# A two-layer attention kernel: half-width mask products, a shorter first front, and a tail that norms rows before it scatters them

**Profile.** How to read it: one execution, slowest core, us unless ns; L and a number is a source line. 1 busy time by engine, 2 the same in 40 slices (tenths; PEclk the granted TensorE clock), 3 DMA queues, 4 the chain that set the end, 5 groups by cost and what they waited for, 6 DMA issues and landing times.

```text
span 857.1 us, 17398 instructions
## 1 busy us (share of the span) xinstructions
PE 710.9 (83%) x6969; PEld 277.3 (32%) x6969; DVE 686.4 (80%) x1174; ACT 579.0 (68%) x1124; POOL 142.6 (17%) x298
## 2 busy tenths in 40 slices
PE   4867999999999876878578999999999999984473
PEld 3533334433443333433231222222222222323353
DVE  5588787779778654977789999999999999784556
ACT  1242777777776756766545999998989899894141
POOL 6223000000000224332341000000000000113402
PEclk9885999999999997989887999999999999998578
DMA  8591011101100000001830010110101000000001
GB/s 279 160 272 49 4 40 40 41 3 40 40 5 3 1 1 1 0 1 38 220 124 27 3 39 3 39 38 4 39 2 40 3 2 4 3 2 1 1 1 49
DMA packets 25549, 35.67 MB, mean 42 GB/s; under 512 B 5705, under 2 KB 12580, under 8 KB 25124
## 3 DMA queue, kind: packets, MB, share of 16 engines
q1 hardware_dynamic: 25468, 34.55, 14.6%
HBM read 20.52 MB, written 14.02 MB: 40 GB/s over the span
## 4 chain that ended last, share of the span: by engine, by line
PE 44%; DVE 35%; ACT 9%; POOL 5%; issue 4%; DMA 2%; SPq 0%; POOLq 0%; ACTq 0%; DVEq 0%
PE ps L1430 15%; DVE nmax L1076 13%; PE ps L1402 10%; DVE nmax_far L1076 10%; PE ps L1374 6%; ACT probs L812 4%; PE ps L1343 2%; POOL rstd L559 2%; DVE nmax_far L1079 2%; DMA X<-x_in 1%; ACT OS L801 1%; PE ps L1411 1%; DVE bn L971 1%; PE ps L1503 1%; PE ps L1382 1%
## 5 line engine op out<-in xcount | busy, mean ns | idle before, releaser
L812 ACT ACTIVATE probs<-ps 128x512 f32<-128x512 f32 (+1 forms) x832 | 437.9, 579 | 117.5 <-PE ps L1402 61.8
L1076 DVE TENSOR_REDUCE nmax<-ps 128x2 f32<-128x1024 f32 (+1 forms) x224 | 266.4, 1199 | 13.2 <-PE ps L1374 7.7
L1430 PE MATMUL ps<-probs,Vx 128*9 128x256 f32 x3328 | 248.7, 374 | 9.1 <-ACT OS L801 7.6
L1076 DVE TENSOR_REDUCE nmax_far<-ps 128x2 f32<-128x1024 f32 (+1 forms) x160 | 190.4, 1190 | 7.5 <-PE ps L1374 6.3
L1374 PE MATMUL ps<-TK,TQ 48*128 48x512 bf16 (+3 forms) x896 | 163.5, 376 | 33.3 <-DVE nmax L1076 14.4
L1402 PE MATMUL ps<-TQ,TK 51*128 51x512 bf16 (+3 forms) x896 | 160.7, 367 | 5.8 <-ACT probs L812 1.8
L1402 PEld LDWEIGHTS ps<-TQ,TK 51*128 51x128 bf16 x896 | 41.3, 93 | 165.9 <-ACT probs L812 150.2
L1430 PEld LDWEIGHTS ps<-probs,Vx 128*9 128x9 f32 x3328 | 51.7, 88 | 127.1 <-issue 64.6
L608 POOL TENSOR_TENSOR nmax<-nmax,zeros 128x16 bf16<-128x16 f32 x32 | 7.1, 222 | 468.0 <-DVE nmax L1084 405.0
L1374 PEld LDWEIGHTS ps<-TK,TQ 48*128 48x128 bf16 x896 | 43.1, 95 | 77.6 <-DVE nmax L1076 34.7
L559 POOL TENSOR_TENSOR rstd<-veps,neg_half 128x4 f32<-128x4 f32 x32 | 33.4, 1043 | 1.6
(11 more groups left out here) (229 smaller groups left out, 817.1 us busy)
## 6 DMA issues: line engine op xcount, KB each, us to landing
stack<-arena SPq DMA_DIRECT2D x8, 768.0 KB, 4.3
TQ<-stack SPq DMA_DIRECT2D x32, 192.0 KB, 3.6
TK<-stack SPq DMA_DIRECT2D x32, 192.0 KB, 4.6
stack<-arena SPq DMA_DIRECT2D x8, 512.0 KB, 4.5
stack<-arena SPq DMA_DIRECT2D x8, 256.0 KB, 2.3
arena<-down_in SPq DMA_DIRECT2D x1, 1536.0 KB, 9.3
X<-x_in SPq DMA_DIRECT2D x2, 512.0 KB, 8.0
TMP<-rope_in SPq DMA_DIRECT2D x1, 1024.0 KB, 13.7
```

Source lines behind the costliest of these rows:

```text
L812: act.activation(probs[:, s % 2, j, 0:width], ps[:, second_bank(L, n, s, j), 0:width], ACT.Exp, scale=SCALE).then_inc(exps, 1)
L1076: dve.tensor_reduce(dst[:, :, pairs[0]], ps[:, at:at + 2, 0:keys], AX.X, ALU.max, negate=True)\
L1430: ins = pe.matmul(ps[32 * j:32 * j + VW, VALUE_BANK, q0:q1], Vx[:, n, kt, j, :], probs[:, s % 2, j, off:off + q1 - q0], start=(first and p ...
```

**Timings so far.**

- median of three runs: 860.2 us
- the profiled execution's own time / its span: 858.88 us / 857.1 us
- mean granted TensorE clock: 0.929
- TensorE busy: 710.9 us (83%)
- VectorE busy: 686.4 us (80%)
- ScalarE busy: 579.0 us (68%)
- mask products of the first pass (L1382): 384, 32.4 us
- mask products of the second pass (L1411): 384, 30.8 us
- chain that ended last, by engine: TensorE 44%, VectorE 35%, ScalarE 9%, GpSimd 5%, issue 4%

**Task.**

```python
scores = jnp.where(causal[None, None], scores, -jnp.inf)      # layer 0 only
att = jax.nn.softmax(scores, axis=-1)
...
# the block behind layer 1: CAP = 64 rows of each batch, 16 heads, causal among the picked rows
# xs = picked rows; x2 = xs + attention(rmsnorm(xs)); xp = x2 + swiglu(rmsnorm(x2))
# the block's output is x with the picked rows replaced by xp; it is layer-normed and added to the stream
def _layernorm(x, axis=-1, eps=1e-05):
    m = jnp.mean(x, axis=axis, keepdims=True)
    v = jnp.var(x, axis=axis, keepdims=True)
    return (x - m) / jnp.sqrt(v + eps)
```

**Patch.**

1. `Plan`: the last eight of the 20 first-pass jobs of period 0 in layer 0 move behind its first second-pass steps (3, 3 and 2 of them at steps 0, 1 and 2). The jobs of period 1 then begin at step 2 (6, 3, 3, 3, 3, 2) in place of step 0.
2. Mask products: of the two halves of contracted rows, one masks only 64 of every 128 columns, and its product is cut to those.
3. The tail: the layer norm behind the last block is taken of the rows of its input (four chunks, on VectorE, GpSimd and ScalarE while the block is computed) and of the one tile `xp`, and the normed rows are then kept or scattered; the last stage is one addition for each chunk. Adding epsilon and the shift move from GpSimd to VectorE for the norms of the tail. In the small attention the mask enters PSUM by a product with the identity, the exponentials read PSUM, the copies of the turned probabilities move from ScalarE to VectorE, and the sums of the softmax come from a column of ones in the values.

The core of the diff:

```diff
+FIRST_OWN = (3, 3, 2)
+FIRST_AHEAD = (0, 0, 6, 3, 3, 3, 3, 2)
...
+            self.front -= sum(FIRST_OWN)
...
+        if self.causal and n == 0:
+            own = self.front + sum(FIRST_OWN[:i])
+            ahead = sum(FIRST_AHEAD[:i])
+            own = [(0, jj) for jj in range(own, own + sum(FIRST_OWN[i:i + 1]))]
+            ahead = [(1, jj) for jj in range(ahead, ahead + sum(FIRST_AHEAD[i:i + 1]))]
+            if own and ahead:
+                return own, ahead
+            jobs = own + ahead
+            return jobs[:(len(jobs) + 1) // 2], jobs[(len(jobs) + 1) // 2:]
...
-            return []
+            return [("max1", 0)] if n == 0 and i == len(FIRST_OWN) - 1 else []
...
-        if self.causal and i == 0 and n == 0:
-            rows.append(("max1", n))
...
+            def late_power(name, half, c):
+
+                t = late_tiles(name, c)
+                pool.wait_ge(sem("late_veps"), late(name, half, c))
+                pool.tensor_tensor(rstd[:, t], veps[:, t], neg_half[:, t], ALU.pow).then_inc(sem("late_rstd"), 1)
...
-            post("post2", True)
-            for b in range(B):
+            for half in range(2):
+                for c in range(2):
+                    inv_std("post2", half=half, c=c)
+            def keep_rows(b):
 
                 pool.wait_ge(sem("sel"), b + 1)
                 if b == 0:
 
                     pool.wait_ge(sem("pv1"), PLANS[1].n * NG)
+                else:
+                    pool.wait_ge(sem("qm"), 4)
                 for t in range(KT * b, KT * b + KT):
                     pool.tensor_scalar(FF["kept"][:, t, :], ident[:, :], FF["nsel"][:, t:t + 1], None, ALU.mult)\
                         .then_inc(sem("kept"), 1)
-            for i in range(2):
+            def rms(i):
 
                 pool.wait_ge(sem("ssq"), i + 1)
...
-            post("post3", False)
-
+
+            keep_rows(0)
+            for half in range(2):
+                for c in (2, 3):
+                    late_power("post2", half, c)
+            late_power("x", 0, 0)
+            late_power("x", 0, 1)
+            rms(0)
+            late_power("x", 0, 2)
+            late_power("x", 0, 3)
+            keep_rows(1)
+            rms(1)
+            late_power("xp", 0, 0)
...
+            def late_veps(name, half, c):
+                t = late_tiles(name, c)
+                dve.wait_ge(sem("norm_stats_a"), norms_before(name, half, c) + 1)
+                dve.tensor_scalar(veps[:, t], mv[:, t, 1], LN_EPS, None, ALU.add).then_inc(sem("late_veps"), 1)
+
+            def late_shift(name, half, c):
+                t = late_tiles(name, c)
+                dve.wait_ge(sem("late_rstd"), late(name, half, c))
+                dve.scalar_tensor_tensor(out=shift[:, t], in0=mv[:, t, 0], scalar=-1.0, in1=rstd[:, t],
+                                         op0=ALU.mult, op1=ALU.mult).then_inc(sem("late_shift"), 1)
...
-                    branch_moments(1, 2)
-                    branch_moments(1, 3)
+                    for c in (2, 3):
+                        branch_moments(1, c)
+                        late_veps("post2", 0, c)
+                    for c in (2, 3):
+                        late_shift("post2", 0, c)
                 elif step == "residual":
-                    residual("post2", 2)
-                    residual("post2", 3)
-                    second_moments("post2", 2)
-                    second_moments("post2", 3)
+                    for c in (2, 3):
+                        residual("post2", c)
+                        second_moments("post2", c)
+                        late_veps("post2", 1, c)
+                    for c in (2, 3):
+                        late_shift("post2", 1, c)
+                elif step[0] == "x":
+                    c = int(step[1])
+                    if step[2:] == "shift":
+                        late_shift("x", 0, c)
+                    else:
+                        moments("x", 0, c, lambda c, t: XN[:, TC * c + t, :])
+                        late_veps("x", 0, c)
+                elif step == "rows":
+                    st = sem("norm_bn_a")
+                    dve.wait_ge(sem("ffn_xp"), 1)
+                    dve.bn_stats(bn[:, 0, :], FF["xp"]).then_inc(st, 1)
+                    dve.wait_ge(st, TC * norms_before("xp", 0, 0) + 1)
+                    dve.bn_aggr(mv[:, 0, :], bn[:, 0, :]).then_inc(sem("norm_stats_a"), 1)
+                    late_veps("xp", 0, 0)
+                    dve.wait_ge(sem("late_rstd"), late("xp", 0, 0))
+                    dve.tensor_scalar(FF["xp"], FF["xp"], mv[:, 0, 0:1], rstd[:, 0:1], ALU.subtract, ALU.mult)\
+                        .then_inc(sem("xp"), 1)
...
-                moments("post3", 0, c, last_tile)
-            for c in range(CHUNKS):
-                if c < 2:
-                    norm("post3", 0, c, last_tile, TMP)
-                residual("post3", c)
+                dve.tensor_tensor(X[:, t, :], X[:, t, :], bank(LAST_BANK[c]).rearrange("p (t c) -> p t c", t=TC), ALU.add)\
+                    .then_inc(sem("x_added_a"), 1)
...
-                    for x in range(2 if masked else 0):
+                    for x in (1, 0) if masked else ():
                         for e in range(2):
                             rows = slice(64 * e, 64 * e + 64)
                             o = ps[:, at + e, 0:len(pairs) * keys].rearrange("p (r k) -> p r k", r=len(pairs))
-                            ins = pe.matmul(o[:, :, keys - P:keys], half_bf[rows, x, 0:P],
-                                            half_bf[rows, x, P:2 * P].unsqueeze(1).to_broadcast([64, len(pairs), P]),
-                                            start=False, stop=(x == 1), skip_group_check=True)
+                            m = half_bf[rows, x, P + 64 * x:2 * P].unsqueeze(1)
+                            ins = pe.matmul(o[:, :, keys - P + 64 * x:keys], half_bf[rows, x, 0:P],
+                                            m.to_broadcast([64, len(pairs), P - 64 * x]),
+                                            start=False, stop=(x == 0), skip_group_check=True)
...
-                            ins = pe.matmul(ps[:, second_bank(L, n, s, 2 * pair + e), 0:P * blocks],
-                                            half_bf[rows, x, 0:P], half_bf[rows, x, 2 * P:(2 + blocks) * P],
-                                            start=False, stop=(x == 1), skip_group_check=True)
+                            o = ps[:, second_bank(L, n, s, 2 * pair + e), 0:P * blocks]
+                            m = half_bf[rows, x, 2 * P:(2 + blocks) * P]
+                            if x == 0:
+                                o, m = (v.rearrange("p (b q) -> p b q", b=blocks)[:, :, 0:64] for v in (o, m))
+                            ins = pe.matmul(o, half_bf[rows, x, 0:P], m, start=False, stop=(x == 1),
+                                            skip_group_check=True)
...
-LAST_BANK = (0, 3, 7, 2)
+LAST_BANK = (4, 6, 5, 7)
...
+    dve.memset(f["v"][:, :, DH], 1.0).then_inc(sem("v_ones"), 1)
+    post2("x0")
+    post2("x1")
...
+        if i == 0:
+            post2("x0shift")
+            post2("x1shift")
+            post2("x2")
...
+    post2("x2shift")
+    post2("x3")
+
+    dve.wait_ge(sem("ffn_copied"), FFN_COPIES.index("qT") + 1)
     for c in range(4):
         hs = slice(4 * c, 4 * c + 4)
         dve.tensor_tensor(f["qm"][:, hs], f["qT"].unsqueeze(1).to_broadcast([P, 4, P]),
                           f["headmask"][:, hs].unsqueeze(2).to_broadcast([P, 4, P]), ALU.mult)\
             .then_inc(sem("qm"), 1)
+    post2("x3shift")
 
     for c in range(4):
         hs = slice(4 * c, 4 * c + 4)
         dve.wait_ge(sem("s_ps"), c + 1)
-        link(dve.tensor_tensor(f["s"][:, hs], bank(c).rearrange("p (h k) -> p h k", h=4),
-                               f["mask2"].unsqueeze(1).to_broadcast([P, 4, P]), ALU.add))
-        link(dve.tensor_reduce(f["smax"][:, hs], f["s"][:, hs], AX.X, ALU.max, negate=True))
+        link(dve.tensor_reduce(f["smax"][:, hs], bank(c).rearrange("p (h k) -> p h k", h=4), AX.X, ALU.max,
+                               negate=True))
         dve.tensor_scalar(f["sbias"][:, hs], f["smax"][:, hs], SCALE, None, ALU.mult).then_inc(sem("s_max"), 1)
     for c in range(4):
-        hs = slice(4 * c, 4 * c + 4)
-        dve.wait_ge(sem("s_exp"), c + 1)
-        link(dve.tensor_reduce(f["sden"][:, hs], f["s"][:, hs], AX.X, ALU.add))
-    link(dve.reciprocal(f["sden"], f["sden"]))
+        dve.wait_ge(sem("pT_ps"), c + 1)
+        dve.tensor_copy(f["pT"][:, 4 * c:4 * c + 4, :], bank(c).rearrange("p (h q) -> p h q", h=4))\
+            .then_inc(sem("pT"), 1)
     dve.wait_ge(sem("o_ps"), 1)
+    link(dve.reciprocal(f["sden"], ps[:, 1, :].rearrange("p (h v) -> p h v", v=32)[:, :, DH]))
     dve.tensor_tensor(f["o"].rearrange("p (h d) -> p h d", h=H),
-                      ps[:, 0, :].rearrange("p (h v) -> p h v", v=32)[:, :, 0:DH],
+                      ps[:, 1, :].rearrange("p (h v) -> p h v", v=32)[:, :, 0:DH],
...
```

(141 more changed lines are left out.)

15 lines of the change are left out of this document (6 added, 9 removed).

**Estimate beforehand.** Layer 0 was taken as bound by TensorE and VectorE together, the tail by a serial chain over all engines. 860.2 - 3.5 (first period) - 3.5 (masks) - 9 (tail) = 844.2 us; predicted 844.5 us, range 838 to 852.

**After the run.** Change in run time: -0.72%.

The changed kernel takes 853.7 us (median of six, 852.03 to 855.27) against 859.8 us before (six runs): a ratio of 0.9928, interval 0.9905 to 0.9952. It is faster by 6.1 us, where 15.7 us were forecast.

A forecast was written before the change was run, and what follows sets the result against it.

The forecast's parts named there:

- the first period: Layer 0, period 0: moving eight first-pass jobs behind the first second-pass steps was to gain 3.5 us net.
- the masks: Mask products: cutting one half of each set was to save 7 us of TensorE, half counted: 3.5 us.
- the tail: Behind the last block, ahead of the router and in the small attention: 5, 3 and 1 us less, together 9 us.
- The start: Layer 0, period 0: with eight jobs moved behind them, second-pass steps were to start about 8 us earlier.
- What is given back: Period 0 with 28 VectorE jobs, not 20: 33 us against some 28.5, plus maxima through DRAM; 4 to 5 us lost.
- The forecast's own strongest case against itself: TensorE waits at period 0's steps 0 and 3, VectorE starves; 8 us lost, masks nothing, tail 4: 864 us; slower 0.03.
- Norms ahead of the router: Tail: two pairs of norms lose epsilon and shift on GpSimd and overlap better, 3 us less.
- Small attention: Tail: loses mask additions and copies, but ScalarE takes on eight norms ahead of its exponentials; 1 us less.
- Behind `xp`: End of tail: 2 us norming one tile, 4.7 us returning products, 0.7 us addition; about 5 us less.

**Why the prediction was wrong, and where it was right.**

The forecast took 3.5 us for the first period, 3.5 us for the masks and 9 us for the tail, and gave 844.5 us; 853.7 us were measured.

**The first period was forecast to gain 3.5 us and lost 7.4 us in the profile, 5.5 us in the total; this is the main cause of the miss.** With the order of the first period put back alone, the kernel took 848.2 us against 853.7 us; there masks and tail together were worth 11.4 us of the 12.5 forecast. The 7.4 us are read from the first first-pass job of layer 0 to "the mark", the moment at which GpSimd has split the second maxima of period 1: 50.7 us before, 58.2 us in the changed kernel, 50.3 us with the order put back. The forecast let the second-pass steps start 8 us earlier and gave 4 to 5 us back for 28 jobs in the period in place of 20. Two steps of that failed.

- *The start.* From first job to first second-pass score 22.1 us became 17.7 us, a gain of 4.4 us and not 8. The maxima of the first rows go through DRAM before a score may use them. With eight jobs fewer ahead, TensorE reached that score before they were there and stood still for 3.98 us (the first hole). With five jobs moved in place of eight there was no such wait, and the stretch was 2.9 us shorter.
- *What is given back.* From that score to the mark 28.7 us became 40.5 us, 11.9 us more and not 4.5. The forecast set 33 us for this part, which is 28 jobs on a VectorE that never waits. VectorE's work came to 31.3 us (23.9 before), so the work was about right. (The forecast took 24 us for 20 jobs, from a row of 30 us; one period, 28.4 us, has 22.6 us.) What it left out is the waiting: VectorE was idle for 9.2 us of this part, 4.8 before. The turn of the second maxima, a product of TensorE, stands directly behind the job whose maxima it needs; it waited 3.46 us for VectorE's last reduction and GpSimd's split (the second hole), with six independent jobs behind it. With two of these put ahead the wait was 0.94 us and the stretch 2.3 us shorter, of which 1.6 us lie behind the first score. With five jobs moved and the two put ahead, the stretch was 5.4 us shorter.

The forecast also made no sum over the whole stretch. From first job to the mark VectorE has 45.1 to 45.7 us of work in each of the eight kernels, and the stretch lasted 50.7 us before. Moving jobs makes none of them cheaper: at most 5.3 us were to be won, and only if VectorE never waited. The 3.5 us lay within that, but needed most of VectorE's waits to go. Its idle time rose from 5.3 to 12.4 us. The forecast's own strongest case against itself, TensorE waiting in program order for maxima while VectorE starves, is what happened in the first period. It was set at 8 us lost in front (7.4 measured), but left out of the sum. The Trainium skill says on its page "PSUM — Partial Sum Buffer" (section "Engine vs sequencer instructions") that TensorE's matmuls start and complete in program order; the trace agrees, as no job behind a waiting product started in either hole.

The clock has a part of it. It fell to 1.2 GHz at 79.0 us, inside the second hole, and stayed there for 17 us. With 22 extra products in the two holes and nine between the front jobs, it was at 0.91 of full speed between 75 and 96 us (0.58 without), and the stretch was 1.8 us shorter, extra work included; by an estimate that adds back the 1.4 us by which these products lengthened VectorE's first wait, the clock is worth up to about 3 us. This share overlaps with that of the stalls: in the kernel with both edits (five jobs moved, two jobs ahead of the turn) the stretch at the low clock shrank as well, to 10.2 us. Its 52.75 us are 2 us above the old 50.7. Its VectorE was idle for 7.5 us, against 5.3, and one wait of 2.85 us fell at the first step, which has no job beside it. So the stalls, with the low clock that came with them, explain most of the loss in the stretch.

In the total this isn't shown. With both edits the kernel still took 853.1 us (851.56 to 853.75), 5 us more than with the old order. In its profile, against that of the kernel with the old order, 2.5 us lie in the first stretch and 3.3 us between period 7 of layer 0 and the last maxima of layer 1, on the same instructions; whether the order of the first period has to do with the second part stays open.

**Masks: forecast 3.5 us, measured about 2.1 us over six of the eight periods, 0.35 us in each.** The mechanism was right. From start to start four 128-column mask products took 0.12 us before and take 0.09 us with one half cut. TensorE's busy time fell by 0.77 us a period, against the forecast's 7 us for eight. The term mis-sized is the share of it that shows: half was counted, somewhat over four tenths came. VectorE is busy for 24.4 of 30 us there; which of its waits took the rest wasn't tested.

**Tail: forecast 9 us, measured 8.1 us.** The sum fits, the parts less well, and no run separates them:

- Norms ahead of the router: 3 us forecast. From the last rows of attention to the router's scores 17.8 us became 15.0 us.
- Small attention, from the picked rows' positions up to `xp`: 1 us forecast; 35.5 us became 33.2 us.
- Behind `xp`: 5 us forecast; 14.6 us became 11.7 us. The forecast's own terms, 2 + 4.7 + 0.7 us in place of 10.6 + 1.2 us, give 4.4 us and not 5. The 32 returning products were put at 4.7 us and took 6.4 us. They took 3.8 us before, at full clock (1.00 from 842.5 to 848 us); now they start behind a pause of 2.1 us, in which TensorE waits for the norm of `xp`, and run at a mean clock of 0.58. What the shorter chain gains is thus partly given back at the lower clock; whether the pause brought it wasn't tested.

That the tail's sum came so near is in part luck: the second part won 1.3 us more and the third 2.1 us less than forecast.

In sum the profile has -8.1 (tail), -2.1 (six periods), +7.4 (first period), +0.8 (between) and -3.7 (a load of x, not the change's), together -5.7 us of the span's -5.6 us.

**What to carry to other kernels.**

Before moving work to start a second stage sooner, add up the work of the fullest engine over the whole stretch, from a point ahead of the move to a point behind it: its idle time there is all that can be won. Count its waits at the new places too, not only its work. Then walk the in-order queue and ask at each product what it will wait for at its new place, above all where it needs a round trip through DRAM or the last result of the engine that it feeds: independent work belongs ahead of such a product, not behind it. And cut the traces at the same instructions, since a change made of three parts can hide 11 us won and 5.5 us lost in a difference of 6 us.

**What the runs showed of the hardware.**

- The way of a small write to DRAM was longer while other loads ran. In the changed kernel the first maxima (`nmaxd<-nmaxT`, 12 KB) took 4.51 us while the DMA engines had a mean busy share of 0.87; the second ones, with 0.04, were followed by their read within 1.4 us. In three other kernels the first write took 2.18 us at a share of 0.63, 2.95 us at 0.68 and 4.05 us at 0.79. The Trainium skill, page "DMA: Bandwidth & Descriptors", section "Anatomy of one DMA — SWDGE (gpsimd) path", puts the fixed cost of one DMA at about 2 us for transfers issued in another way, from GpSimd; the busy case here is above that and the idle one below.
- Extra products didn't reliably lift TensorE's clock. 22 of them in the two holes, beside nine between the front jobs, shortened its second low stretch from 17 to 3.4 us; one behind each front job from the fourth on and one at either hole, in the kernel with five jobs moved and two put ahead of the turn, left 13.6 us where the kernel without them had 10.2 us.
- The granted clock also fell for about 10 us at the end of layer 0's attention (near 301 to 316 us) in three of the eight profiled kernels and not there in the others, with the same program in that place. In one of them TensorE had been busy for 9.59 of the 10 us before. Why isn't known.
